# Unread identity products on TensorE before six waits of a two-layer decoder kernel

**Profiler page.** How to read it: one execution, slowest core, us unless ns; L and a number is a source line. 1 busy time by engine, 2 the same in 40 slices (tenths; PEclk the granted TensorE clock), 3 DMA queues, 4 the chain that set the end, 5 groups by cost and what they waited for, 6 DMA issues and landing times. The chain is left out here.

```text
span 1213.6 us, 17333 instructions; the slowest of 8 cores (1207.8 to 1213.6 us)
## 1 busy us (share of the span) xinstructions
PE 998.7 (82%) x6750; PEld 741.5 (61%) x6750; DVE 941.9 (78%) x932; ACT 669.3 (55%) x1095; POOL 835.3 (69%) x481
## 2 busy tenths in 40 slices
PE   2334898999899899989999999999899956978224
PEld 0112676777677687767767776777687734946112
DVE  1894978997898799789979987997988715345886
ACT  2226657856865775587478658856965312312223
POOL 0244878987996898799879968987999901111610
PEclk8666999999999999999999999999999978977566
DMA  8206001301410140022004001300310107000000
GB/s 242 67 19 227 1 13 57 124 1 37 156 36 1 54 140 1 19 87 87 1 19 174 1 18 41 135 1 2 130 45 1 36 0 236 1 1 1 1 0 17
DMA packets 37905, 67.73 MB, mean 56 GB/s; under 512 B 21440, under 2 KB 28352, under 8 KB 32192
## 3 DMA queue, kind: packets, MB, share of 16 engines
q1 hardware_dynamic: 37824, 66.63, 16.9%
HBM read 61.12 MB, written 5.51 MB: 55 GB/s over the span
## 5 line engine op out<-in xcount | busy, mean ns | idle before, releaser
L873 POOL TENSOR_TENSOR m_h<-m_h,m_c_b 128x1024 f32<-128x1024 f32 x256 | 599.4, 2370 | 92.5 <-DVE m_h L965 92.5
L965 DVE TENSOR_TENSOR_SCAN m_h<-m_dA,m_bu 128x1024 f32<-128x1024 f32 x256 | 571.3, 2271 | 44.5 <-PE m_bu L455 38.6
L712 ACT ACTIVATE m_dA<-m_delta,m_a_neg 128x504 f32<-128x504 f32 x512 | 333.6, 708 | 60.1 <-DVE m_h L965 60.1
L455 PE MATMUL m_bu<-m_diag,m_duT 64*128 64x256 f32 x2048 | 272.1, 400 | 37.1 <-DVE m_h L965 36.9
L476 PEld LDWEIGHTS m_y<-m_ident,m_h 128*128 128x128 f32 x2048 | 231.6, 142 | 79.4 <-issue 62.0
L476 PE MATMUL m_y<-m_ident,m_h 128*128 128x128 f32 x2048 | 274.7, 278 | 0.9 <-POOL m_h L873 0.9
L455 PEld LDWEIGHTS m_bu<-m_diag,m_duT 64*128 64x128 f32 x2048 | 186.7, 189 | 93.1 <-DVE m_h L965 55.4
L894 POOL TENSOR_TENSOR m_diag<-m_ident,m_bT 128x1024 f32<-128x1024 f32 x32 | 61.5, 1923 | 18.1 <-ACT m_bT L756 18.1
L535 PE MATMUL m_bank_q<-m_w_in,m_xg 128*128 128x128 f32 x512 | 63.2, 277 | 1.7 <-DVE m_sz L1014 1.7
L535 PEld LDWEIGHTS m_bank_q<-m_w_in,m_xg 128*128 128x128 f32 x512 | 60.3, 193 | 2.6 <-DVE m_sz L1014 2.0
L619 PE MATMUL m_bank_q<-m_w_out,m_sz 128*128 128x256 f32 x256 | 60.4, 380 | 1.6 <-DVE m_xtok L1023 0.9
(11 more groups left out here) (294 smaller groups left out, 1313.2 us busy)
## 6 DMA issues: line engine op xcount, KB each, us to landing
m_c_b<-c_scr SPq DMA_DIRECT2D x32, 1024.0 KB, 6.3
m_xg<-in_xT SPq DMA_DIRECT2D x32, 128.0 KB, 2.7
m_xtok<-in_x SPq DMA_DIRECT2D x8, 512.0 KB, 7.1
m_cg<-in_cT SPq DMA_DIRECT2D x8, 512.0 KB, 5.9
w_ternary<-m_c_b SPq DMA_DIRECT2D x2, 1024.0 KB, 3.9
t_w<-w_ternary SPq DMA_DIRECT2D x2, 1024.0 KB, 14.1
b_tern<-w_quantised SPq DMA_DIRECT2D x1, 1536.0 KB, 11.1
m_w_in<-in_w_in SPq DMA_DIRECT2D x1, 1024.0 KB, 7.3
```

Source lines behind the costliest of these rows:

```text
L455: last = nc.tensor.matmul(out, duT[rows, k % 3, tau, :], diag[rows, (4 * j + nq) % DIAG_RING, tau], start=True, stop=True)
L712: nc.scalar.activation(dA[:, block_no % DA_RING, :, n, :, 1:], by_tile(delta[:, k % DELTA_RING, :])[:, :, :, 1:], ACT.Exp, scale=a_neg[:, ...
L873: nc.gpsimd.tensor_tensor(h[:, s % H_RING], h[:, s % H_RING], c_b[:, nq].rearrange("p n (h b t) -> p h b n t", h=2, t=P)[:, half], ALU.mul ...
L965: nc.vector.tensor_tensor_scan(h[:, s % H_RING].rearrange("p b n t -> p (b n t)"), dA[:, block_no % DA_RING, half * 2:half * 2 + 2].rearra ...
```

**Timings so far.**

| what | value |
|---|---|
| time, median of 3 | 1216.05 us (1215.88 to 1217.62) |
| the profiled execution | 1215.38 us, span of its slowest core 1213.6 us |
| spans of the eight cores | 1207.8 to 1213.6 us |
| PE, DVE, ACT, POOL busy | 82%, 78%, 55%, 69% of the span |
| TensorE: last product of the scan block ends, first product of retention begins | 996.72 us, 1003.32 us |
| data of retention's first large products lands (r_c) | 1007.27 us |
| granted clock, 985 to 1011 us | 0.50 |
| granted clock, 1015 to 1032 us | 1.00 |
| granted clock, 1135 to 1174 us (WKV, first Bitnet tile) | 0.50 |
| granted clock, 1176 to 1178, 1183 to 1184, 1191 to 1192, 1193 to 1194, 1203 to 1209 us | 1.00, 0.50, 1.00, 0.50, 0.50 |

**Reference program.**

```python
x = _layernorm(x + mamba(x))
x = _layernorm(x + retention(x, ctx, ctx))
x = _layernorm(x + ternary_ffn(x))
x = _layernorm(x + attention(x))
x = _layernorm(x + wkv(w, u, x, ctx))
x = _layernorm(x + bitnet_ffn(x))

# retention: scores are summed over all 64 sequences, then
A = maximum(abs(masked.sum(axis=0)), 1.0)
O = einsum('hst,bthe->bshe', A, V)
Y = (O - mu) / sqrt(var + GN_EPS) * gn_gamma + gn_beta
W = relu(x @ wg_w)
out = W * Y @ wo_w

# WKV: one recurrence over time for every sequence and channel
no = maximum(o, u + kt); A = exp(o - no); E = exp(u + kt - no)
y = (A * p + E * vt) / (A * q + E)
no2 = maximum(w + o, kt); A2 = exp(w + o - no2); E2 = exp(kt - no2)
p, q, o = A2 * p + E2 * vt, A2 * q + E2, no2

# Bitnet: activations quantised by row, weights by matrix
gate = silu(qlinear(x, w_gate)); up = qlinear(x, w_up)
out = qlinear(gate * up, w_down)
```

**Change tried.** Ahead of a wait in retention, of the two waits for WKV's result, and of the wait for the quantised input of each of Bitnet's four tiles, TensorE now multiplies a 128x128 fp32 operand into a PSUM bank that nobody reads at that point. There are 40 products in retention (of the two halves of the score tile), 70 and 24 in WKV, and 14 for each Bitnet tile, of the identity with itself.

```diff
+def idle_products(nc, bank, left, right, count):
+
+    for _ in range(count):
+        nc.tensor.matmul(bank[:, 0:P], left, right, start=True, stop=True)
...
     def pe(self, pe):
         nc, a, b = self.nc, self.sh.a, self.sh.b
 
+        idle_products(nc, b[3], self.s_acc[:, 0], self.s_acc[:, 1], 40)
         pe.wait_ge(self.mask_in, 32)
         pe.wait_ge(self.sc_ready, 2)
...
         for h in range(HALVES):
 
+            idle_products(nc, self.sh.a[h], ident[:], ident[:], (70, 24)[h])
             pe.wait_ge(self.y_ready, h + 1)
             for t in range(TPH):
...
             if wide:
                 i, par = wide
 
+                idle_products(nc, self.sh.b[1], self.sh.ident[:], self.sh.ident[:], 14)
                 pe.wait_ge(self.x_quant, i + 1)
                 for k in range(KD):
```

**Effect.** New time over old: 1.0094, so slower.

The changed kernel took 1227.49 us (median of 4, 1226.41 to 1230.36) against 1216.05 us of the kernel before in the same session (median of 3); the ratio is 1.0094, with a 95% interval of 1.0070 to 1.0118. That is 11.4 us more, and outside the predicted range of 1213.0 to 1219.3 us.

The account below looks back on a forecast made before the run. The prediction took TensorE's tail waits to be mostly short of clock, not work. Retention +2.5 us, WKV nothing and Bitnet -2.0 us summed to +0.5 us: 1216.6 us, range 1213.0 to 1219.3 us.

Parts of the forecast that it names:

- the change buys clock: Tail: TensorE's waits are mostly short of clock, not work; added products ahead of useful ones raise it from 0.50 to 1.00.
- Retention, +2.5 us predicted: Retention: 40 added products delay the products with the scores from 1014.9 to 1017.4 us, on the path: +2.5 us.
- The queue itself: Retention's 40 added products: 11 slow in 5 us and 29 fast in 7 us, 12 us, ending near 1011.8 us.
- The room of 7.7 us: Retention: from the block's opening near 999.6 us to the first large products at 1007.32 us, when their data lands.
- WKV, no change predicted: WKV: 70 products fill about 19 us of a 21.74 us wait; the chain is VectorE's, faster transposes save nothing.
- Bitnet, -2.0 us predicted: Bitnet: half a microsecond from the first tile and net -1.5 us from the later tiles, together -2.0 us.
- the later tiles: Bitnet: 14 products (3.4 us) push transposes back, mostly into VectorE waits; gate and up take 1.9, not 3.57 us; net -1.5 us.
- The first tile: Bitnet: 14 products fit its 7.52 us wait and may leave the clock up; about 1 us at most, half taken.

**Why the prediction was wrong.**

**The main cause.** Retention's 40 added products multiply real score values, 12 us of gap-free fp32 work on each of the eight cores. On cores 0, 1, 4 and 5 they brought TensorE's granted clock down from 1.00 to 0.81, and on core 1 it stayed at or below that from 1009 to 1168 us. The ternary stage after it hangs on TensorE and took 43.7 us there instead of 36.5 us; the slowest core sets the time, and on that core, core 1, the five stages took 222.4 us where they had taken 210.2 us. With a tile of zeros in those 40 products, and everything else of the change in place, the kernel took 1216.70 us, 0.9977 of before, and the ceiling was absent; with those 40 products alone, WKV's and Bitnet's left out, it took 1229.83 us, 1.0088 of before. Why it is the values that do it, no run shows.

**The step that failed: "the change buys clock".** The prediction priced TensorE's clock at two levels, 0.50 and 1.00, and took the added products to move it only from the lower to the upper. The traces show a third, 0.81, between them, that the products themselves bring on. Its price within one execution: 219.1 us from the last score sum to the last down products on the four cores that had it, 209.3 us on the four that had not, of which the ternary stage makes 7.3 us, attention 1.6 us and retention 1.1 us (taken before rounding). No term of the sum spoke of the ternary stage, as no product was added there.

**Retention, +2.5 us predicted.** The direction was right, the size too small: on cores at full clock the stage went from 32.8 to 36.9 us, +4.0 us. The queue itself was sized well for core 1: it was forecast to end near 1011.8 us, and with zeros in the 40 products it ended at 1011.3 us on a core whose block opened at the same time. Two things were left out. The room of 7.7 us was core 1's; on other cores of the kernel before the data had landed some 2 us sooner after the last score sum (core 0: the first large products started 5.5 us after the first copy of the sums, against 7.7 us on core 1), so that, as means over eight cores, the products with the scores began 2.8 us later with the zeros than before. And behind them another 1.3 us was lost: while TensorE waited for the group norm the clock fell again, to 0.50 on the core of the run with zeros, and the 16 matmuls of the output product took 7.17 us, against 4.05 us on core 1 before, whose clock had stayed at 1.00 there. Six of the eight cores, all but 1 and 2, had paid for such a fall before as well, with a clock of 0.50 within 1014 to 1023 us.

**WKV, no change predicted.** Right: 42.4 us before, 42.5 us after, on cores with and without the ceiling. The 70 products fitted ahead of the first result, with 3.07 us to spare on core 1.

**Bitnet, -2.0 us predicted.** Right in size, and in reason for the later tiles: 35.9 to 33.9 us. On core 1 gate and up of the third tile took 3.57 us before and 1.89 us after, and the pushed-back transposes disappeared in the wait for VectorE. The first tile, from which half a microsecond was taken, gave 0.3 us there: its 14 products ended 4.85 us before the data came, the clock was down at 0.50 again, and gate and up took 3.39 us instead of 3.60. With the retention products left out, the kernel took 1215.18 us, 0.9976 of before (0.9954 to 0.9998), and Bitnet is the only stage that was shorter by more than 0.1 us.

**Attention, not in the sum.** It took 62.4 us before, and 59.6 us after on cores at full clock, 60.4 us in the run with zeros, but 63.0 us where retention had no added products. So the later arrival goes with a shorter attention, which paid back half or more of what retention lost. A likely reason is that its short waits and bursts fell otherwise among the rises and falls of the clock; that wasn't tried, and the stage varies from 59.4 to 63.9 us among the cores of the kernel before alone. On the four cores without the ceiling the sum was 209.3 us against 210.0 us before, -0.7 us, where +0.5 us had been forecast; and the kernel with zeros, which has the queue and not the ceiling, took 1216.70 us where 1216.6 us had been predicted. That is luck: retention cost 4.1 us and not 2.5, attention gave 2.0 us that no term had, and the two nearly made up for each other.

**What to carry to other kernels.**

Products that only keep TensorE's clock up should multiply zeros or the identity, never whatever tile is at hand: here the same 40 products cost 1.2% with the scores (1.0094) and nothing with zeros (0.9977), and neither the identity in WKV nor that in Bitnet brought a ceiling on (no window at 0.81 in the profiled execution without retention's products). Even so the gain was small: 0.24%, with the products of WKV and Bitnet alone. Look at the granted clock of all cores, not of the slowest alone, and at stages far behind the change: a loss that sits in an untouched stage, on some cores only, with its matmuls longer by nearly one ratio (here 4.38 to 3.62 us and 4.44 to 3.74 us), is clock and not queue. Count added products so that they end before the data they wait for lands: with 14 products in retention instead of 40 the stage took 32.5 us, no more than before (32.8 us). But not so early that the clock falls again, as it did before Bitnet's first tile (0.50 after a wait of 4.85 us). What they push back must be paid by a wait further on.

**What the runs showed of the hardware that was not expected.**

- A ceiling of 0.81 on the granted clock came to pairs of cores: 0 and 1 with 4 and 5 in the profiled execution after, 4 to 7 with retention's products alone, 0 and 1 when WKV's products multiplied the scores and retention had none. In the first and last of these, cores 2 and 3, of the same die as 0 and 1, ran at 1.00 meanwhile (1036 to 1046 us after, 1137 to 1142 us with the scores in WKV), so it doesn't always take a whole die.
- It outlasts the work that brings it on: on core 1 until 1168 us, 157 us past the end of retention's products, though TensorE had idle waits of up to 3.3 us in attention. From its onset it held for 159 us on cores 0 and 1 and for 161 us on cores 4 and 5. What ends it wasn't tried.
- The scan before it, with TensorE busy for 96% of the time from 200 to 900 us, had a clock of 0.98 to 1.00 in every window of 100 us on core 1 of the kernel before. Being busy alone doesn't bring the ceiling. Which of the two factors of a product counts wasn't tried, nor why one pair of cores has it and not another.
- The ceiling doesn't seem to be bound to the change: of 44 executions of the kernel before beside the experiments, two, at 1228.19 and 1228.30 us, show one pair of cores with mean clocks of 0.890 to 0.896 beside 0.906 to 0.912 on the rest, the mean clocks that the cores under the ceiling had when only retention's products were in place (0.891 to 0.897). These executions left no more than their mean clocks. By the same sign the change turned a rare event into one of every execution: of its four, three had four cores at 0.916 or less beside others at 0.925 to 0.933, and one had all eight at 0.916 or less.
